# Schedule margins, the placement of projection inputs and the engine of the group-norm spread in a fused attention and feed-forward kernel

## What was changed

The diff does five things. (1) The chunks of `x` for the passes of batches 1 to 3 rotate through the six homes of `xT`; before, every other half went to four further homes in the tile of the attention output (`at_sb`, as `x_second`), which now holds only the second half of batch 0, so that the first load of attention output waits for the last pass over that half. (2) The ternary weights are asked for from tile 100 on, not 115. (3) The scheduler's landing times of `store rotated`, `load x` and `load w` are lower. (4) The spread of the group norm is done by four small VectorE instructions and no longer by four of ScalarE; VectorE's moments no longer wait for the spread before. (5) TensorE's order has no longer the rule that scores go last in the choice just after values.

```diff
--- before.py
+++ after.py
@@ -99,6 +99,7 @@
 
 ROT_DOUBLE = 14
 
+
 X_HOMES = 6
 PREP = 24
 
@@ -161,25 +162,19 @@
 
 
 ONCE = len(PASSES) - 2 * (B - 1)
-
-X_LAST = max(p for p, (b, h, _) in enumerate(PASSES) if b < B - 1 and (h == 0) != (b == 0))
+LAST_ONCE = [max(p for p in range(ONCE) if PASSES[p][1] == h) for h in range(2)]
 
 
 def x_home(p, c):
 
-
-    b, h, _ = PASSES[p]
-    if b < B - 1:
-        return (c, b) if (h == 0) == (b == 0) else (X_HOMES + c, b)
-    home = (4 * h + c + 4) % X_HOMES
-    return home, B - 1 if home < 4 else h
+    at = 4 * (p - ONCE + 1) + c if p >= ONCE else c
+    return at % X_HOMES, at // X_HOMES
 
 
 def x_front(p, c):
 
-    home, _ = x_home(p, c)
-    users = [q for q in range(p) if any(x_home(q, k)[0] == home for k in range(DC))]
-    return users[-1] if users else None
+    at = 4 * (p - ONCE + 1) + c - X_HOMES
+    return None if at < 0 else LAST_ONCE[0] if at < 4 else ONCE - 1 + at // 4
 
 
 def x_load(p, c):
@@ -209,11 +204,11 @@
 ITEM = namedtuple("ITEM", "what a b", defaults=(0, 0))
 
 ABS_AT = [0 + int(4 * i) for i in range(PREP)]
-TERN_AT = [115 + int(3 * i) for i in range(PREP)]
+TERN_AT = [100 + int(3 * i) for i in range(PREP)]
 
 HAND_OVER = {"pe": .3, "act": .4, "dve": .3, "pool": .3}
-LANDS = {"load q": 4.5, "load k": 7.5, "load v": 6.0, "store v": 7.0, "store rotated": 8, "store a": 4.5, "load a": 6.5,
-         "store out": 2.5, "load wo": 9.0, "load x1": 8.0, "load weight": 12.0, "load x": 8, "load w": 8, "load rope": 5.0, "load lambda": 6.0, "load first": 2.5}
+LANDS = {"load q": 4.5, "load k": 7.5, "load v": 6.0, "store v": 7.0, "store rotated": 6.0, "store a": 4.5, "load a": 6.5,
+         "store out": 2.5, "load wo": 9.0, "load x1": 8.0, "load weight": 12.0, "load x": 6.5, "load w": 6.5, "load rope": 5.0, "load lambda": 6.0, "load first": 2.5}
 
 
 def width(n):
@@ -262,7 +257,7 @@
         return 1.4 if STEPS[a].r else 1.15
     return {"mean": 0.2, "variance": 0.2, "totals": 0.2, "copy": 0.55, "hidden": 0.55, "sum": 1.1,
             "lambda": 0.3, "normalise": 0.65, "high": 0.63, "early": 3.1, "product": 0.22, "moments": 1.55,
-            "spread": 0.9, "deviation": 0.16, "ternary": 1.25, "all sums": 0.3, "scales": 0.3, "constants": 0.7, "minus lambda": 0.2,
+            "spread": 0.5, "deviation": 0.16, "ternary": 1.25, "all sums": 0.3, "scales": 0.3, "constants": 0.7, "minus lambda": 0.2,
             "load q": 1.0, "load k": 1.9, "load first": 0.5, "load x1": 0.5, "load wo": 0.48, "load a": 0.5, "store v": 0.45,
             "store rotated": 0.45, "store a": 0.45, "store out": 0.5, "load weight": 0.5, "load v": 0.5, "load lambda": 0.8, "lambda sums": 0.5,
             "hidden low": 1.32, "rsqrt": 1.5, "rotate": 1.35, "low": 1.3, "group": 1.5, "settle": 1.25, "side": 1.1}.get(what, 0.06)
@@ -371,7 +366,7 @@
         if a % 8 == 0 and a >= 16:
             out.append(ITEM("store a", a // 8 - 2))
     elif what == "moments":
-        out = [ITEM("product", 8 * a + 7)] + [ITEM("spread", a - 1)] * (a > 0)
+        out = [ITEM("product", 8 * a + 7)]
     elif what == "spread":
         out = [ITEM("mean", a)] + [ITEM("settle", a - 1)] * (a > 0)
     elif what == "deviation":
@@ -421,7 +416,7 @@
     elif what == "store a":
         out = [ITEM("settle", a)]
     elif what == "load a":
-        out = [ITEM("store a", 8 * (a // 8) + 7), ITEM("fill", P_LAST[X_LAST], 1)]
+        out = [ITEM("store a", 8 * (a // 8) + 7), ITEM("fill", P_LAST[LAST_ONCE[1]], 1)]
         if a >= 2:
             out.append(ITEM("fill", JOB("wo", (a - 2) // 8, 0, (a - 2) % 8, 0), 3))
     elif what == "load wo":
@@ -454,7 +449,7 @@
            [ITEM(what, c) for c in range(CHUNKS) for what in ("mean", "variance")], [ITEM("totals")]],
     "act": [[ITEM("exponent", n, m) for n, m in _maps], [ITEM("evict", n, h) for n, h in _halves],
             [ITEM("load rope", h) for h in range(2)], [ITEM("load lambda")], [ITEM("lambda")],
-            *[[ITEM("copy", j) for j in OF_KIND[kind]] for kind in ("V", "x1T", "up")], [ITEM("spread", c) for c in range(CHUNKS)],
+            *[[ITEM("copy", j) for j in OF_KIND[kind]] for kind in ("V", "x1T", "up")],
             [ITEM("hidden", j) for j in OF_KIND["gate"]], [ITEM("normalise", j) for j in LN_JOBS], [ITEM("sum", i) for i in range(PREP)],
             [ITEM("side", i) for i in range(PREP)],
             [ITEM("load x", p, c) for p in range(ONCE, len(PASSES)) for c in range(DC)], [ITEM("load w", i) for i in range(len(WLOADS))]],
@@ -463,7 +458,7 @@
             *[[ITEM("empty", j) for j in PROJECTION + MIXING if j.kind in kinds]
               for kinds in ("EO", ("x1T",), ("up", "gate"), ("wo", "y"))],
             [ITEM("early", j) for j in O_JOBS[:ROT_FIRST]], [ITEM("high", j) for j in O_JOBS[ROT_FIRST:]],
-            [ITEM(what, c) for c in range(CHUNKS) for what in ("moments", "deviation")],
+            [ITEM(what, c) for c in range(CHUNKS) for what in ("moments", "spread", "deviation")],
             [ITEM("lambda sums"), ITEM("minus lambda")], [ITEM("all sums"), ITEM("scales"), ITEM("constants")],
             [ITEM("ternary", i) for i in range(PREP)]],
     "pool": [[ITEM("factor", n) for n in _heads], [ITEM("hidden low", j) for j in OF_KIND["gate"]],
@@ -619,10 +614,7 @@
             if not heads:
                 return None
             soon = min(h[0] for h in heads)
-
-            back = order[e][-1].what == "values" if order[e] else False
-            return min((h for h in heads if h[0] <= soon + FIRST[h[2].what][1]),
-                       key=lambda h: (back and h[2].what == "scores", FIRST[h[2].what][0], h[0]))
+            return min((h for h in heads if h[0] <= soon + FIRST[h[2].what][1]), key=lambda h: (FIRST[h[2].what][0], h[0]))
         if not heads:
             return None
         soon = min(h[0] for h in heads)
@@ -785,7 +777,8 @@
         F = [PS[:, m, :] for m in range(BANKS)]
 
 
-        s_xin = [sem(f"s_xin{k}") for k in range(X_HOMES + DC)]
+        s_xin = [sem(f"s_xin{k}") for k in range(X_HOMES)]
+        s_xsecond = [sem(f"s_xsecond{k}") for k in range(DC)]
         s_win = [sem(f"s_win{k}") for k in range(2)]
         s_qin = [sem(f"s_qin{k}") for k in range(4)]
         s_kin = [sem(f"s_kin{k}") for k in range(2)]
@@ -844,7 +837,6 @@
         s_gmv = sem("s_gmv")
         s_gm = sem("s_gm")
         s_rv = sem("s_rv")
-        s_alink = sem("s_alink")
         s_gv = sem("s_gv")
         s_norm = sem("s_norm")
 
@@ -914,9 +906,6 @@
 
         def t4_of(u):
             return x1[:, 4:8, :] if rotated_home(u) else t4
-
-        def x_at(home):
-            return xT[:, home, :] if home < X_HOMES else x_second[:, home - X_HOMES, :]
 
         def v_home(i):
 
@@ -974,7 +963,7 @@
             def load_a(i):
                 b, k = divmod(i, NT)
                 if i == 0:
-                    sp.wait_ge(s_ffull, INDEX[P_LAST[X_LAST]] + 1)
+                    sp.wait_ge(s_ffull, INDEX[P_LAST[LAST_ONCE[1]]] + 1)
                 if k == 0:
                     for slot in range(2):
                         sp.wait_ge(s_rast[slot], 16 * 4 * (b + 1))
@@ -1024,10 +1013,12 @@
             for what, a, b in ORDER["sp"]:
                 if what == "load first":
                     src = x_parts[b, :, a * BANK:(a + 1) * BANK]
-                    home = X_HOMES * a + b
-                    if home == X_HOMES:
-                        sp.wait_ge(s_xin[1], 16)
-                    sp.dma_start(x_at(home), src).then_inc(s_xin[home], 16)
+                    if a == 0:
+                        sp.dma_start(xT[:, b, :], src).then_inc(s_xin[b], 16)
+                    else:
+                        if b == 0:
+                            sp.wait_ge(s_xin[1], 16)
+                        sp.dma_start(x_second[:, b, :], src).then_inc(s_xsecond[b], 16)
                 elif what == "store v":
                     store_v(a)
                 elif what == "store rotated":
@@ -1108,9 +1099,13 @@
 
             def x_part(job, c):
 
-                home, load = x_home(pass_of(job), c)
+                p = pass_of(job)
+                if p < ONCE and PASSES[p][1]:
+                    pe.wait_ge(s_xsecond[c], 16)
+                    return x_second[:, c, :]
+                home, load = x_home(p, c)
                 pe.wait_ge(s_xin[home], 16 * (load + 1))
-                return x_at(home)
+                return xT[:, home, :]
 
             def fill(job, piece):
                 bank = F[BANK_OF[job][0]]
@@ -1227,7 +1222,7 @@
                 if front is not None:
                     act.wait_ge(s_ffull, INDEX[P_LAST[front]] + 1)
                 at = T * b + BANK * h
-                act.dma_start(x_at(home), x_parts[c, :, at:at + BANK]).then_inc(s_xin[home], 16)
+                act.dma_start(xT[:, home, :], x_parts[c, :, at:at + BANK]).then_inc(s_xin[home], 16)
 
             def load_w(i):
                 if i >= 2:
@@ -1261,14 +1256,6 @@
                 freed(act, job)
```

(28 more changed lines are left out.)

## What the kernel has to compute

```python
# x: (4, 1024, 512); 16 query heads, 4 key/value heads, DH = 32, each head has two score maps
def _L0_attn_ref(x, Wq, Wk, Wv, Wo, ...):
    q, k, v = project and split(x)                 # rotary embedding on q1, q2, k1, k2
    a1 = softmax(q1 k1^T * scale + causal mask); a2 = softmax(q2 k2^T * scale + causal mask)
    out = (a1 - lam * a2) @ v
    mean = jnp.mean(out, axis=(1, 3)); var = jnp.var(out, axis=(1, 3))   # per head, over time and width
    out = (out - mean) * jax.lax.rsqrt(var + EPS)
    out = out * gn_w + gn_b
    return out.reshape(B, T, 2 * H * DH) * (1.0 - LAMBDA_INIT) @ Wo
def _L0_ffn_ref(x, W_up, W_gate, W_down):          # weights quantised to -1, 0, 1 times a scale
    return (silu(x @ wu.T) * (x @ wg.T)) @ wd.T
x = _layernorm(x + _L0_attn_ref(x, ...))
x = _layernorm(x + _L0_ffn_ref(x, ...))
```

## Where the time went without the edit

| | value |
|---|---|
| median of 3 runs | 2203.33 us (2199.53 to 2205.62) |
| profiled execution, its own time | 2203.33 us |
| its span | 2201.3 us |
| granted TensorE clock, mean | 0.994 |
| busy: PE / weight loads / DVE / ACT / POOL | 2132.3 / 1375.0 / 1684.0 / 1458.0 / 1193.6 us |
| share of the span: PE / DVE / ACT / POOL | 97% / 77% / 66% / 54% |
| DMA | 255.49 MB, mean 116 GB/s |

### Its profile

The page is one execution under the profiler, slowest core; times in us unless marked ns, Lnnn a source line. Parts: engine busy times, 40 slices in busy tenths (PEclk is TensorE's granted clock), DMA queues, the critical chain, the costliest instruction groups (busy, mean ns, idle before and its releaser), DMA issues. The chain is left out here.

```text
span 2201.3 us, 41404 instructions
## 1 busy us (share of the span) xinstructions
PE 2132.3 (97%) x13442; PEld 1375.0 (62%) x13442; DVE 1684.0 (77%) x3701; ACT 1458.0 (66%) x3450; POOL 1193.6 (54%) x1919
## 2 busy tenths in 40 slices
PE   8999999999999999999999999999999999999998
PEld 4666666666666666666666666666666666644443
DVE  4888788889889888888878878888877888743333
ACT  0777777667777777778677767767677777722232
POOL 0577666677655745555545655665554555531232
PEclk9999999999999999999999999999999999999999
DMA  7676566857653422222532322342532112021000
GB/s 253 198 211 217 191 213 203 244 174 222 189 164 116 121 72 68 92 59 72 173 115 63 87 68 72 98 130 68 154 92 68 51 42 87 30 77 48 1 20 20
DMA packets 257427, 255.49 MB, mean 116 GB/s; under 512 B 31296, under 2 KB 199360, under 8 KB 255168
## 3 DMA queue, kind: packets, MB, share of 16 engines
q1 hardware_dynamic: 246016, 220.26, 33.3%
q10 hardware_dynamic: 11200, 32.58, 4.6%
HBM read 181.48 MB, written 71.30 MB: 115 GB/s over the span
## 5 line engine op out<-in xcount | busy, mean ns | idle before, releaser
L1368 POOL TENSOR_TENSOR linv<-lsum,powers 128x2 f32<-128x2 f32 x512 | 408.7, 798 | 425.2 <-ACT e_long L1220 341.4
L1220 ACT ACTIVATE e_long<-e_long,nmax 128x768 f32<-128x768 f32 (+3 forms) x512 | 504.9, 987 | 161.2 <-DVE nmax L1443 157.7
L1443 DVE CUSTOM_DVE_ANT_0 e_long<-PS,mask_b 128x768 f32<-128x768 f32 (+3 forms) x512 | 516.2, 1019 | 74.8 <-PE PS L1086 56.3
L1086 PE MATMUL PS<-kstk,qstk 128*128 128x384 f32 (+5 forms) x1536 | 473.2, 413 | 20.9 <-DVE nmax L1443 10.2
L1086 PEld LDWEIGHTS PS<-kstk,qstk 128*128 128x128 f32 x1536 | 269.3, 189 | 143.2 <-issue 79.5
L1210 ACT ACTIVATE dt_long<-PS 128x512 f32<-128x512 f32 (+3 forms) x544 | 259.5, 514 | 121.2 <-PE PS L1067 114.4
L1514 DVE SCALAR_TENSOR_TENSOR e_long<-e_long,coef 128x1024 f32<-128x1024 f32 (+3 forms) x256 | 276.4, 1080 | 82.2 <-POOL coef L1369 81.7
L1220 ACT ACTIVATE e_short<-e_short,nmax 128x384 f32<-128x384 f32 (+3 forms) x512 | 283.0, 557 | 11.4 <-DVE nmax L1443 10.6
L1381 POOL TENSOR_TENSOR hid<-th,hid 128x512 f16<-128x512 f32 x128 | 148.3, 1161 | 251.6 <-ACT hid L1262 131.2
L1369 POOL TENSOR_SCALAR coef<-lsum,linv,neglam 128x1 f32<-128x1 f32 x512 | 229.5, 448 | 53.4
L1067 PE MATMUL PS<-ident,e_long 128*128 128x128 f32 x1664 | 240.5, 276 | 11.3 <-DVE nmax L1443 4.7
(11 more groups left out here) (125 smaller groups left out, 3345.6 us busy)
## 6 DMA issues: line engine op xcount, KB each, us to landing
qstk<-dq SPq DMA_DIRECT2D x512, 128.0 KB, 2.9
dq<-hl SPq DMA_DIRECT2D x25, 1024.0 KB, 4.9
wr<-in_w_proj ACTq DMA_DIRECT2D x48, 512.0 KB, 4.6
kstk<-dk SPq DMA_DIRECT2D x64, 256.0 KB, 5.1
da<-ra SPq DMA_DIRECT2D x32, 512.0 KB, 3.3
at_sb<-da SPq DMA_DIRECT2D x32, 512.0 KB, 4.1
wt<-in_w_up SPq DMA_DIRECT2D x16, 512.0 KB, 5.9
wt<-in_w_gate SPq DMA_DIRECT2D x16, 512.0 KB, 5.2
```

Source lines behind the costliest of these rows:

```text
L1086: last = nc.tensor.matmul(slot[:, h, :], qstk[:, duo % 4, 2 * r + m, :].bitcast(F32R), kstk[:, g % 2, m, h * w:(h + 1) * w].bitcast(F32R), ...
L1220: nc.scalar.activation(e, e, ACT.Exp, bias=nmax[:, u % 8:u % 8 + 1], scale=-1.0, accum_out=lsum[:, n % 4, m:m + 1]).then_inc(s_exp, 1)
L1368: link(nc.gpsimd.tensor_tensor(linv[:, a % 8, :], lsum[:, a % 4, :], mone, ALU.pow))
L1443: nc.vector.tensor_tensor_reduce(out, slot, mask, -1.0, -NEG, ALU.add, ALU.min, nmax[:, u % 8:u % 8 + 1]).then_inc(s_negmax, 1)
```

## Forecast, written ahead of the run

The prediction took TensorE to bound the kernel. Its terms, +5 us for the spread, +4 for loads, 0 for scores after values and -3 for early fills, sum to +6 on 2203: 2209 us, range 2188 to 2235.

## Timing with the edit

| | before | after |
|---|---|---|
| median | 2203.33 us (2199.53 to 2205.62) | 2219.04 us (2218.55 to 2224.87) |
| profiled execution, its own time / span | 2203.33 / 2201.3 us | 2216.09 / 2214.3 us |
| granted TensorE clock, mean | 0.994 | 0.992 |
| TensorE busy / idle | 2132.3 / 69.0 us | 2141.2 / 73.1 us |

The account below looks back on a forecast made before the run.

Parts of the forecast that it names:

- TensorE bounds the kernel, and that only its idle time can move: Whole kernel: TensorE is busy 2132.3 of 2201.3 us; its instructions stay, so the change can only move about 69 us idle.
- the spread adds 19 us to VectorE, of which a quarter, 5 us, reaches TensorE: Group norm: four small instructions, 32 times, at about 0.15 us each move to VectorE; a quarter reaches TensorE, +5 us.
- two spare homes for x and lower landing times bring back a handful of waits for transfers, 4 us: Loads of x and weights: they come closer to their fills, so a handful of TensorE waits return, together +4 us.
- scores straight after values cost nothing: TensorE's order in attention: scores straight after values take banks ahead of fills, within noise, 0 us.
- earlier ternary weights and the earlier free tile give 3 us back: Thin stretch from 500 to 700 us: TensorE gets fills of the output projection and feed-forward layer, -3 us.
- The way that the prediction left open to the other side: 200 to 700 us: early fills close some 25 us idle, perhaps half returns, VectorE's work hides: 2191 us; faster 0.25.

## Afterwards

### Why the prediction was right in direction and range, and where its sum failed

The prediction was 2209 us, between 2188 and 2235, more likely slower than not. Measured were 2219.04 us, 15.7 us slower, where the sum gave 6.

The main cause of the 15.7 us is the order of work on all engines. A list scheduler, the planner, draws it while the program is built, and it draws all of it anew when any of its estimates moves. The order of the kernel before is an unusually good one: with the planner's estimate for a combine or for a minimum raised by 0.01 us, and the same instructions, the kernel took 2235.52 or 2248.22 us, 32 and 45 us more, so both lost more than the whole change. And the loss stays with the changed kernel's order: with that order kept and the group-norm spread put back on ScalarE, it took 2216.93 us, still 14.7 us above the kernel before. A part with a cause of its own is the wait for the first weights, 3.0 us longer because two loads of x go out ahead of them (with the homes of x changed alone that wait was 8.3 us, against 5.7 before).

The planner's own plan points the same way. Over seven kernels with redrawn orders, the changed one among them, the measured loss is 12.2 us plus 0.95 us for each us of TensorE idle time that the plan has above that of before, with single kernels up to 10 us off. The changed kernel's plan is only 2.6 us worse than that of before, which gives 14.7 of the measured 15.7 us; almost all of that is the 12.2 us by which the kernel before is better than its plan ranks it. In the profiled executions, whose spans differ by 13.0 us, the loss shows as 4.1 us more TensorE idle time and 8.9 us of longer busy time, of which some 4.5 us are an estimate for the lower clock. TensorE falls behind before 600 us: it is idle 9.3 us longer there and 63 matmuls short.

Step by step:

- That TensorE bounds the kernel, and that only its idle time can move: half right. TensorE is busy 97% in both. But its busy time rose from 2132.3 to 2141.2 us with the same 13442 matmuls, in part because the clock is lowered behind gaps: from 400 to 460 us the changed kernel is idle 9.5 us and runs two of three 20 us stretches at a mean of 0.84 and 0.91 of the full clock; the kernel before is idle 2.5 us there at 1.00. So a term of the sum for added idle time should carry the clock with it.
- That the spread adds 19 us to VectorE, of which a quarter, 5 us, reaches TensorE: VectorE's extra time was right (18.5 us), the share was not. With the order of the kernel before and every other item kept in its place the move cost 14.1 us, four fifths of the 17.6 us that VectorE was busy longer; in the order planned for it, undoing the move gave back 1 to 2 us. The share is a matter of order.
- That two spare homes for x and lower landing times bring back a handful of waits for transfers, 4 us: in the changed kernel there is no wait for x; the one for the first weights grew from 5.7 to 8.7 us, since two loads of x went out ahead of it at 0.7 us. With the order of before kept and only the homes changed, three waits for x of 9.7 us in all did appear and the kernel took 2216.14 us, 12.8 us more. The mechanism is real, but it didn't show in the order that was planned with the new homes.
- That scores straight after values cost nothing: as a succession, yes. It never occurs before and occurs 76 times after, and the next matmul starts 202 ns after the last one of the values if it is of scores and 203 ns if it is a transpose (medians in the changed kernel's trace). As an edit of the planner, no: the rule's removal alone cost 16.1 us.
- That earlier ternary weights and the earlier free tile give 3 us back: the feed-forward layer did start 33 us earlier (704.3 against 737.5 us) and idle time from 600 to 800 us fell from 7.5 to 1.0 us. But the output projection of batch 0 began later (591.0 against 564.1 us), and this edit with the lower landing times alone was 12.7 us slower.
- The way that the prediction left open to the other side, that early fills close the idle time of 200 to 700 us, didn't come about: it rose from 25.1 to 28.7 us.

What failed is the form of the sum: local terms, each priced as if the rest of the order stood still. Alone the parts (the spread, the homes, TensorE's rule, and the ternary weights with the landing times) cost 48.9, 36.5, 16.1 and 12.7 us, 114 us in all, and 15.7 together. That the sum came within about 10 us is luck and no confirmation of its terms; the direction, given a chance of 0.47, was forecast from terms that aren't what made the loss.

What stays open: why the order of the kernel before runs 12 us better than its plan ranks it. That it was kept as the best of many measured orders would explain it, but that is only argued. Undoing the homes of x in the changed kernel's order wasn't tried; there the trace alone speaks, by the absence of waits for x.

### What to carry to other kernels

Where a program plans its own order, an edit of an estimate, a preference or a dependency is an edit of everything: build it, and read the plan's idle time before arguing local costs; here that number went with the loss of seven kernels with a correlation of 0.94, though it can't tell kernels apart whose plans differ by a few us. Judge such an edit against edits that change nothing (an estimate moved by 0.01 us), since those alone moved this kernel by 32 and 45 us, and put a physical change into a fixed order to learn its own price. All seven redrawn orders of this kernel lost 12.7 us or more: a kernel with a well-chosen order should be expected to lose when it is redrawn, whatever the edit is for.

### What was not expected of the hardware

A TensorE that is busy 96 to 97% of its time still loses clock: 0.994 of it was granted before and 0.986 in the kernel with the spread alone (span 2253.0 us), which is an estimated 13 and 32 us. In the changed kernel the clock falls in 20 us stretches that have, or follow, 2.6 to 4.9 us of idle time. No single long gap is needed: between 540 and 560 us the mean is 0.83, and the longest gap just before the fall was 1.3 us.

```profile
540.00:560.00 20.00, 17.15 (x101) 0.83 0.72 202
```

Nor does every such stretch lose it: between 280 and 300 us, with 3.7 us of idle time, the clock stays full.

```profile
280.00:300.00 20.00, 16.32 (x93) 1.00 0.70 207
```
